# Moving the running sum F of the middle rounds from SBUF to PSUM

## What was changed

In the middle rounds the sum F lies in a PSUM tile of its own, `Fp`, 128 by 96; the tile is set to zero ahead of the first round, and `finish_round` reads and clears it. The other users of `finish_round` and of `F` stay as they were.

```diff
--- before.py
+++ after.py
@@ -1670,7 +1670,7 @@
 
             return table[first:first + SLOTS, :].rearrange("(p j) d -> p j d", p=P)[:, CH, :]
 
-        def finish_round(dve, own, s_cr, count, before, s_z, pc):
+        def finish_round(dve, own, s_cr, count, before, s_z, pc, F=F):
 
 
             own.do(V.tensor_tensor(Z[:, 0:D], F[:, 0:D], before, ALU.add))
@@ -1911,6 +1911,7 @@
             pu = [[ps(f"r_pu{h}{g}", [P, 4, D], p6) for g in range(2)] for h in range(2)]
             pc = ps("r_pc", [P, D], p6)
             p_end = ps("r_pe", [P, D], p6)
+            Fp = ps("r_F", [P, D], p6)
             s_v, s_ix, s_g, s_up, s_s, s_st, s_ss = (sem("r_vector"), sem("r_rows_set"), s_stream[2],
                                                      sem("r_summed"), sem("r_values"), sem("r_stored"), sem("r_sums"))
             s_c, s_h = quad("r_start_loaded"), quad("r_values_loaded")
@@ -1944,8 +1945,8 @@
             def sums_of(own, h, j, g, S, s_s):
 
                 before = S[:, (h - 1) % 2, J - 1, :] if j == 0 else S[:, h % 2, j - 1, :]
-                own.add(V.scalar_tensor_tensor(out=F[:, 0:D], in0=g[:, j, :], scalar=scan_s[:, h, j, 1:2],
-                                               in1=F[:, 0:D], op0=ALU.mult, op1=ALU.add))
+                own.add(V.scalar_tensor_tensor(out=Fp[:], in0=g[:, j, :], scalar=scan_s[:, h, j, 1:2],
+                                               in1=Fp[:], op0=ALU.mult, op1=ALU.add))
                 last = V.scalar_tensor_tensor(out=S[:, h % 2, j, :], in0=before, scalar=scan_s[:, h, j, 0:1],
                                               in1=g[:, j, :], op0=ALU.mult, op1=ALU.add)
                 if s_s is None:
@@ -2083,7 +2084,9 @@
                 @block.vector
                 def _(dve):
                     own, first = Own(dve, s_v), Own(dve, s_fv)
+                    first.add(V.memset(Fp[:], 0.0))
                     first.do(V.memset(S[:], 0.0))
+
                     def one(r, odd):
                         def step(b, n, h):
                             own.base, own.n = r * per_round + b * per_batch, 0
@@ -2100,7 +2103,7 @@
                             dve.sem_inc(s_turn_v)
                         skewed(dve, (0, step))
                         own.base, own.n = r * per_round + NB * per_batch, 0
-                        finish_round(dve, own, s_cr, r + 1, zs[:], s_z, pc)
+                        finish_round(dve, own, s_cr, r + 1, zs[:], s_z, pc, Fp)
                         assert own.n == 3
                         dve.wait_ge(s_z, r + 1)
                         dve.sem_inc(s_turn_v)
```

## The computation

```python
def _L2_gnn_ref(x, edge_index):
    K = 16
    ALPHA = 0.1
    N = x.shape[0]
    loop = jnp.arange(N, dtype=edge_index.dtype)
    row = jnp.concatenate([edge_index[0], loop])
    col = jnp.concatenate([edge_index[1], loop])
    deg = jax.ops.segment_sum(jnp.ones_like(col, dtype=x.dtype), col, num_segments=N)
    deg_inv_sqrt = jnp.where(deg > 0, jax.lax.rsqrt(jnp.maximum(deg, 1e-30)), 0.0)
    norm = (deg_inv_sqrt[row] * deg_inv_sqrt[col])[:, None]
    h = x
    for _ in range(K):
        h_neighbors = jax.ops.segment_sum(norm * h[row], col, num_segments=N)
        h = (1.0 - ALPHA) * h_neighbors + ALPHA * x
    return h
```

## Where the time went without the edit

| what | value |
|---|---|
| time, median of three runs | 11798.17 us (11795.56 to 11822.71) |
| span of the profiled execution, first to last instruction | 11790.4 us |
| GpSimd (POOL) busy | 8466.8 us, 72% of the span |
| TensorE (PE) busy | 7030.2 us, 60% |
| VectorE (DVE) busy | 6294.9 us, 53% |
| ScalarE (ACT) busy | 4479.5 us, 38% |
| VectorE's sums into F in the middle rounds | 5488 of 322 ns |
| VectorE's sums into S in the middle rounds | 5488 of 313 ns |

### One profiled run, no edit

How to read it: one execution, slowest core, us unless ns; L and a number is a source line. 1 busy time by engine, 2 the same in 40 slices (tenths; PEclk the granted TensorE clock), 3 DMA queues, 4 the chain that set the end, 5 groups by cost and what they waited for, 6 DMA issues and landing times. The chain is left out here.

```text
span 11790.4 us, 143862 instructions
## 1 busy us (share of the span) xinstructions
PE 7030.2 (60%) x21502; PEld 4341.0 (37%) x21502; DVE 6294.9 (53%) x25332; ACT 4479.5 (38%) x15400; POOL 8466.8 (72%) x8690
## 2 busy tenths in 40 slices
PE   4688677967655655555555565555555555664222
PEld 4566666654432332332333233322223223343111
DVE  6577897889644444444444444444444444585222
ACT  5698666988522222222222222222222222365221
POOL 6675765757677777777777777777777777775777
PEclk7665667979877777778777777777877777887555
DMA  7998885668654444444444444444444444464222
GB/s 249 305 253 241 274 275 171 218 219 298 227 156 124 114 117 114 116 114 117 113 113 118 114 116 113 118 114 113 117 115 116 113 115 117 149 206 139 69 71 61
DMA packets 970336, 1804.93 MB, mean 153 GB/s; under 512 B 412878, under 2 KB 423548, under 8 KB 970061
## 3 DMA queue, kind: packets, MB, share of 16 engines
q1 hardware_dynamic: 687725, 1384.14, 34.8%
q0 software_dynamic: 282336, 418.19, 16.3%
HBM read 1070.12 MB, written 738.89 MB: 153 GB/s over the span
## 5 line engine op out<-in xcount | busy, mean ns | idle before, releaser
L365 POOL DMA_INDIRECT r_g<-y_t,idx_s x5768 | 5530.6, 959 | 1944.8 <-issue 1847.5
L1947 DVE SCALAR_TENSOR_TENSOR F<-r_g,scan_s,F 128x96 f32<-128x96 f32 x5488 | 1768.1, 322 | 3988.3 <-DMA r_g<-y_t,idx_s 3157.5
L2076 ACT ACTIVATE H<-r_pu,kc_e 128x96 f32 (+1 forms) x5474 | 1344.8, 356 | 5543.9 <-PE r_pu L2048 5508.9
L2048 PE MATMUL r_pu<-r_S,ident 128*128 128x384 f32 x2688 | 1722.2, 787 | 2837.4 <-DVE r_S L1949 2837.4
L2048 PEld LDWEIGHTS r_pu<-r_S,ident 128*128 128x128 f32 x2688 | 674.8, 277 | 3585.9 <-DVE r_S L1949 3253.4
L1949 DVE SCALAR_TENSOR_TENSOR r_S<-r_S,scan_s,r_g 128x96 f32<-128x96 f32 x5488 | 1716.9, 313 | 0.0
L2030 PE MATMUL r_pu<-H,ident 128*128 (+2 forms) x2744 | 1519.2, 645 | 90.5 <-DMA r_c<-c_t 84.5
L2031 PE MATMUL r_pu<-r_c,ident 128*128 128x384 f32 (+1 forms) x2744 | 1341.4, 576 | 0.0
L2030 PEld LDWEIGHTS r_pu<-H,ident 128*128 128x128 f32 x2744 | 769.7, 281 | 756.7 <-issue 640.0
L2031 PEld LDWEIGHTS r_pu<-r_c,ident 128*128 128x128 f32 x2744 | 663.6, 242 | 555.3 <-issue 352.8
L365 POOL DMA_INDIRECT e_kv<-kv_t,idx_s x392 | 415.7, 1061 | 250.9 <-issue 127.3
(11 more groups left out here) (334 smaller groups left out, 12314.7 us busy)
## 6 DMA issues: line engine op xcount, KB each, us to landing
r_c<-c_t SPq DMA_DIRECT2D x686, 384.0 KB, 3.9
y_t<-H SPq DMA_DIRECT2D x672, 384.0 KB
r_g<-y_t,idx_s POOLq DMA_INDIRECT x5880, 2.5
kv_t<-n_kv SPq DMA_DIRECT2D x49, 776.0 KB, 6.8
y_t<-d_yx SPq DMA_DIRECT2D x98, 384.0 KB
agg_t<-e_S SPq DMA_DIRECT2D x49, 416.0 KB, 4.4
x1s_t<-e_xb SPq DMA_DIRECT2D x50, 384.0 KB, 4.9
h_t<-e_h SPq DMA_DIRECT2D x50, 384.0 KB, 5.1
```

The costliest lines, as they stand in the source:

```text
L365: G.indirect_dma_start(out=to(j), out_offset=None, in_=table, in_offset=bass.IndirectOffsetOnAxis(ap=idx_s[:, h, j:j + 1], axis=0)).then_i ...
L1947: own.add(V.scalar_tensor_tensor(out=F[:, 0:D], in0=g[:, j, :], scalar=scan_s[:, h, j, 1:2], in1=F[:, 0:D], op0=ALU.mult, op1=ALU.add))
L2048: last = T.matmul(pu[h % 2][g][:], ident[:], S[:, h % 2, 4 * g:4 * g + 4, :], start=False, stop=True)
L2076: last = A.activation(v[:, j, :], pu[h % 2][j // 4][:, j % 4, :], ACT.Copy, scale=k[:, j, 0:1])
```

## Expected

The prediction took GpSimd's gathers to bound the middle rounds: 11 ns excess times 5488 gathers is 60 us, two thirds of it about 40 us off the kernel before, giving 11,760 us, range 11,725 to 11,808.

## On the chip

The edit saved 0.55% of the run time.

The changed kernel takes 11738.41 us, median of five runs (11735.72 to 11739.34), against 11798.17 us before, median of five (11795.56 to 11822.71; two runs more than in the table above, with the same median and range): 59.8 us less. The ratio is 0.9945, with a 95% interval of 0.9934 to 0.9957.

A forecast was written before the change was run, and what follows sets the result against it.

The forecast's parts named there:

- the gathers set the pace in the middle rounds: Middle rounds: GpSimd's gathers, 956 ns busy and about 328 ns before the next, make batches of about 10.1 us; VectorE waits.
- the second read from SBUF is what collides: Sum into F: reading one SBUF tensor ends its hits, where gathers take 1.02 or 1.03 us against 0.95 us undisturbed.
- hits at the sum into S: Middle rounds, gathers beside VectorE's S sum: these hits, rarer than F's, were expected to stay, some with new alignments.
- the time that all hits cost: Gathers of the fourteen middle rounds: mean excess of about 11 ns, times 5488 gathers, 60 us.
- two thirds of it as the gain: Middle rounds: share of the 60 us expected to go with the F hits, about 40 us off.
- PSUM as an operand costs VectorE little: VectorE additions: 0.25 us from PSUM against 0.26 us from SBUF; at round ends a few us in all at most.
- one more hit at S in each of the 686 batches: Middle rounds, sums longer or shifted by PSUM: 0.08 us per batch, 55 us more, 11,853 us; chance of slower by over 0.3% 0.06.

## Looking back

### Why the prediction was right, and where it was off

The main cause of the measured outcome: VectorE's sum into F read two tensors from SBUF, and each gather that GpSimd started 100 to 119 ns after such a sum had begun took about 1.02 us instead of 0.94 us. Such a lengthened gather (0.98 us or more) is called a hit here. Within a middle round GpSimd issues one gather after the other, 0.30 us apart, and so sets the round's length: each hit moved the end. The change left the sum one tensor in SBUF. Hits at the F sum fell from 616 of the 5488 gathers of the fourteen middle rounds (648 in a second profile of the kernel before) to none, and the kernel from 11798.17 to 11738.41 us.

- That the gathers set the pace in the middle rounds, and VectorE's own durations do not: right. VectorE's sums got no shorter (322 to 323 ns and 313 to 314 ns), and the middle rounds still went from 7032.0 to 6978.5 us, with 53.2 us of busy time taken off GpSimd and the rest of the kernel unchanged at 4758 us.
- That the second read from SBUF is what collides: right, and shown by taking the two halves of the change apart (in both kernels F's running sum is left out, its instructions are not). With F's output left in PSUM but its second tensor read from SBUF again, the gain was gone (ratio to before 1.0001, interval 0.9992 to 1.0011; 654 hits at F). With F's output back in SBUF and only the read from PSUM, the gain was all there (0.9947, interval 0.9930 to 0.9963; no hit at F).
- That hits at the sum into S, which still reads two tensors from SBUF, stay, some with new alignments: right. There were 91 and 199 in the two profiles of the kernel before and 163 after. With S, too, reading one tensor from SBUF (its running sums left out) there was no hit left at all.
- The size was too small. The prediction took the time that all hits cost, 60 us, and two thirds of it as the gain, 40 us; the medians differ by 59.8 us, inside the range. The mis-sized term is this product. The share: the hits that are gone, F's less the new ones at S, are 707 less 163 of 707 in the profile that the prediction read, 77%, and 847 less 163 of 847 in a second profile of the same kernel, 81%. The cost of all hits: in the first profile 707 hits of 79 ns, 56 us, a little less than the 60 us that came from rounded means; in the second 847 hits of 81 ns, 69 us. So one profile was a narrow base: the number of hits itself differs from one execution to another. Against the second profile the hits account for 55.9 us; the few us from there to the difference of the medians are no more than the executions of one kernel differ among themselves (11795.56 to 11822.71 us for five of the kernel before), and were not traced further.
- That PSUM as an operand costs VectorE little: right. The median F sum went from 319 to 323 ns, off the path, and the pauses of GpSimd at the thirteen ends of rounds came to 119.4 us before and 119.3 us after.
- That the kernel could become slower by one more hit at S in each of the 686 batches: this did not come. S hits stayed below 200 in every profile.

The Trainium skill's page "SBUF — State Buffer", section "Who interferes with whom", says that a VectorE instruction with two SBUF inputs contends with a GpSimd instruction that reads SBUF, and that one with at most one SBUF input does not, outside what it calls the 2-port perf modes. The traces agree: of the gathers that start 100 to 119 ns into an F sum, 639 of 639 are hit when it reads two tensors from SBUF, and none when it reads one, of 157 with the output in PSUM and of 161 with it in SBUF.

### What to carry to other kernels

Where GpSimd issues gathers back to back and VectorE works beside it, look at the spread of the gathers' durations, not only at their mean: a second peak (here 1.02 us beside 0.944 us) that coincides with VectorE's starts tells of a collision, and the peak's count times its excess is the most that can be won. Take the count from more than one profile: here it was 707 and 847 for the same kernel. An accumulator of an instruction that reads one other tensor from SBUF can lie in PSUM if there is room; here it was the read that mattered, not the write. The gain is counted on the engine that sets the pace, however little time the moved instruction itself gains or loses.

### What was not expected of the hardware

Who waits depends on a few tens of nanoseconds, and the wait goes both ways. In the kernel before, a gather that starts 30 to 89 ns into an F sum is not held up; the sum is, by up to about 60 ns, and by the more the later the gather starts. From 90 to 99 ns it is one or the other: 69 of 80 gathers are not hit and the sum loses up to 70 ns, 11 are hit. From 100 to 119 ns the gather is always hit. The durations of the F sum's line tell it (minimum, median and maximum in ns), first in the kernel before:

```profile
engine op xcount: duration ns min/median/max, first and last start us, forms
L1947 DVE SCALAR_TENSOR_TENSOR F<-r_g,scan_s,F x5488: 317/319/389, 3143.5 to 10167.2; 128x96 f32<-128x96 f32 x196
```

The same line in the kernel after, with one tensor read from SBUF:

```profile
L1948 DVE SCALAR_TENSOR_TENSOR r_F<-r_g,scan_s,r_F x5488: 321/323/325, 3142.6 to 10112.3; 128x96 f32<-128x96 f32 x196
```

With both tensors read from SBUF and the output in PSUM:

```profile
L1948 DVE SCALAR_TENSOR_TENSOR r_F<-r_g,scan_s,F x5488: 325/327/396, 3151.3 to 10177.5; 128x96 f32<-128x96 f32 x196
```

With one tensor read from SBUF and the output in SBUF:

```profile
L1948 DVE SCALAR_TENSOR_TENSOR F<-r_g,scan_s,r_F x5488: 312/315/317, 3152.2 to 10116.9; 128x96 f32<-128x96 f32 x196
```

The long tail (389 and 396 ns) is there exactly when the sum reads two tensors from SBUF. Neither side waits for the other's whole row in the trace: the gather loses about 0.08 us to a sum of 0.32 us, the sum at most 0.07 us to a gather of 0.94 us. The wait ends at about the same moment of the sum whenever the gather began. Beside S sums of the kernel before, gathers took 1.025 us on the mean when they started 100 to 109 ns into the sum, 1.020 us at 110 to 119 ns, 0.998 us at 130 to 139 ns (two gathers) and 0.966 us at 160 to 169 ns (two). The 115 that started 200 to 309 ns into a sum of 313 ns, which was still running, took 0.945 us and lost nothing. The Trainium skill's page "SBUF — State Buffer", section "SBUF: two separate sides", says that whichever starts first gets the shared ports for the whole instruction; these durations differ from that if an instruction is what a row of the trace spans, and for a gather beside such a sum the measurement decides.

The two engines also fall into step. In the timeline of before, a gather first holds up a sum, and the next gather is then hit:

```profile
6012.50 0.37 DVE L1947 SCALAR_TENSOR_TENSOR F<-r_g,scan_s,F 128x96 f32<-128x96 f32 x1
6012.58 0.94 POOL L365 DMA_INDIRECT r_g<-y_t,idx_s  x1 [0.30 <-issue]
...
6013.13 0.32 DVE L1947 SCALAR_TENSOR_TENSOR F<-r_g,scan_s,F 128x96 f32<-128x96 f32 x1
...
6013.72 0.32 DVE L1947 SCALAR_TENSOR_TENSOR F<-r_g,scan_s,F 128x96 f32<-128x96 f32 x1
6013.83 1.03 POOL L365 DMA_INDIRECT r_g<-y_t,idx_s  x1 [0.30 <-issue]
```

The F sum of 6012.50 is held up by 0.05 us (0.37 us). The next two F sums follow at steps set by it, 6013.13 and 6013.72, and the gather that comes 1.25 us after the first one starts 0.11 us into the second of them and takes 1.03 us. Had the sum not been held up, that gather would by these rows have started about 0.16 us into it, an estimate; at that distance the two gathers beside S sums lost 0.02 us. It is the rule in this trace: 519 gathers held up an F sum (324 ns or more, against a median of 319 ns); the next gather started beside an F sum 472 times, always 106 to 122 ns into it, and was hit every time, and 47 times it started beside no sum and was not hit. So 472 of the 616 hits at F follow a collision that itself cost the end nothing. With F's second tensor in PSUM the F sum is never held up (321 to 325 ns), and this chain is gone.
